# A graph-attention layer on 8 cores: one load for W and both vectors, another order of the first loads, and three of the first four blocks in plain fp32

**Profiler page.** The page is one execution under the profiler, slowest core; times in us unless marked ns, Lnnn a source line. Parts: engine busy times, 40 slices in busy tenths (PEclk is TensorE's granted clock), DMA queues, the critical chain, the costliest instruction groups (busy, mean ns, idle before and its releaser), DMA issues.

```text
span 226.4 us, 2663 instructions; the slowest of 8 cores (224.2 to 226.4 us)
## 1 busy us (share of the span) xinstructions
PE 207.8 (92%) x780; PEld 145.7 (64%) x780; DVE 187.2 (83%) x194; ACT 132.2 (58%) x310; POOL 147.1 (65%) x72
## 2 busy tenths in 40 slices
PE   5677898999999999999999999999999999999940
PEld 3525555576777767676767685858585858587730
DVE  0049999798989898989898989898989999790580
ACT  2059769756666666666666666666666672341460
POOL 0046866787878787777878786969695989900200
PEclk9699999999999999999999999999999999999996
DMA  3999999999999999574755465646554700000023
GB/s 72 215 374 317 323 337 319 336 338 328 321 341 342 319 326 295 203 216 159 194 178 198 173 192 181 194 171 189 172 205 163 203 9 0 3 0 0 0 93 103
DMA packets 14292, 45.84 MB, mean 202 GB/s; under 512 B 1856, under 2 KB 4416, under 8 KB 13376
## 3 DMA queue, kind: packets, MB, share of 16 engines
q1 hardware_dynamic: 14272, 45.62, 62.7%
HBM read 44.57 MB, written 1.05 MB: 201 GB/s over the span
## 4 chain that ended last, share of the span: by engine, by line
PE 78%; DMA 5%; DVE 4%; POOL 4%; SPq 3%; issue 2%; ACT 1%; POOLq 0%
PE acc L725 52%; PE acc L736 24%; DMA x_sb<-x 5%; POOL w_lo L391 4%; SPq L325 2%; DVE res L622 1%; DVE x_work L277 1%; PE sum_ps L774 1%; PE row_ps L774 1%; PE sum_ps L790 1%; DVE bn L650 1%; DVE sum_ps L582 1%; DVE w L551 1%; ACT res L518 0%; ACT w_hi L475 0%
## 5 line engine op out<-in xcount | busy, mean ns | idle before, releaser
L391 POOL TENSOR_TENSOR w_lo<-w,w_hi 128x1024 fp32r<-128x1024 f32 x48 | 114.6, 2395 | 37.0 <-ACT w_hi L475 24.3
L475 ACT CAST w_hi<-w 128x1024 fp32r<-128x1024 f32 x47 | 49.3, 1050 | 59.9 <-DVE w L551 59.9
L551 DVE SCALAR_TENSOR_TENSOR w<-row_ps,node_q,adj_sb 128x1024 f32<-128x1024 f32 x63 | 80.4, 1277 | 1.5 <-PE acc L736 1.5
L585 DVE SCALAR_TENSOR_TENSOR sum_ps<-w,node_v,sum_ps 128x1024 f32<-128x1024 f32 x63 | 80.6, 1279 | 0.1
L725 PE MATMUL acc<-w_hi,x_hi 128*128 128x512 f32 x192 | 57.7, 421 | 1.6 <-ACT w_hi L468 1.4
L736 PE MATMUL acc<-w,x_whole 128*128 128x512 f32 x128 | 57.7, 592 | 0.0
L725 PE MATMUL acc<-w_lo,x_hi 128*128 128x512 f32 x192 | 52.2, 394 | 2.8 <-POOL w_lo L391 2.8
L725 PE MATMUL acc<-w_hi,x_lo 128*128 128x512 f32 x192 | 51.3, 389 | 0.0
L725 PEld LDWEIGHTS acc<-w_hi,x_hi 128*128 128x128 f32 x192 | 35.6, 188 | 17.1 <-issue 11.0
L725 PEld LDWEIGHTS acc<-w_lo,x_hi 128*128 128x128 f32 x192 | 35.5, 188 | 12.6 <-POOL w_lo L391 5.6
L725 PEld LDWEIGHTS acc<-w_hi,x_lo 128*128 128x128 f32 x192 | 36.0, 188 | 7.6
(11 more groups left out here) (56 smaller groups left out, 73.8 us busy)
## 6 DMA issues: line engine op xcount, KB each, us to landing
adj_sb<-adj SPq DMA_DIRECT2D x64, 512.0 KB, 6.2
x_sb<-x SPq DMA_DIRECT2D x7, 1024.0 KB, 15.0
rows_t<-x_rows_t SPq DMA_DIRECT2D x2, 512.0 KB, 9.8
x_sb<-x SPq DMA_DIRECT2D x2, 512.0 KB, 10.1
res<-x_rows SPq DMA_DIRECT2D x1, 1024.0 KB, 22.9
out<-res SPq DMA_DIRECT2D x4, 256.0 KB, 2.3
w_nat<-W SPq DMA_DIRECT2D x1, 256.0 KB, 3.1
w_t<-W_t SPq DMA_DIRECT2D x1, 256.0 KB, 19.7
```

The lines of the kernel that those rows point to most:

```text
L391: nc.gpsimd.tensor_tensor(w_lo[:, b % RING, :], w[:, b % RING, :], w_hi[:, b % RING, :].bitcast(F32), ALU.subtract).then_inc(lo_ready, 1)
L475: nc.scalar.copy(w_hi[:, b % RING, :], w[:, b % RING, :]).then_inc(hi_ready, 1)
L551: nc.vector.scalar_tensor_tensor(w[:, b % RING, :], row_ps[:, :], node_q[:, b:b + 1], adj_block(b).bitcast(U32), ALU.max, ALU.min).then_in ...
L585: made = nc.vector.scalar_tensor_tensor(sum_ps[:, :], w[:, b % RING, :], v, sum_ps[:, :], ALU.mult, ALU.add)
```

**Old kernel.**

| what | value |
|---|---|
| time, median of 3 runs (lowest to highest) | 228.37 us (228.15 to 229.7) |
| the profiled execution's own time | 228.21 us |
| its span on the slowest core (core 5) | 226.4 us |
| TensorE busy | 207.8 us, 92% of the span |
| VectorE busy | 187.2 us, 83% |
| GpSimd busy | 147.1 us, 65% |
| ScalarE busy | 132.2 us, 58% |
| bytes moved | 45.84 MB, mean 202 GB/s |

**Reference program.**

```python
def _L0_gnn_ref(x, adj, W, a1, a2):
    h = x @ W.T
    src = h @ a1
    dst = h @ a2
    e = leaky_relu(src[:, None] + dst[None, :], negative_slope=0.2)
    e = where(adj == 0, -9e15, e)
    attention = softmax(e, axis=1)
    return attention @ h
out = layernorm(x + _L0_gnn_ref(x, adj, W, a1, a2), axis=-1)
# x: 8192 x 256 float32, adj: 8192 x 8192 int32, W: 256 x 256, a1 and a2: 256
```

**Modification.** W, a1 and a2 come as one array of 258 columns in one load. The first vector is made 2 columns wide instead of 128 and broadcast when it is used. The first x load is of 2 blocks, the next two end at blocks 4 and 8; W_t and the residual rows are loaded after adjacency block 44. Blocks 0 and 2 join the plain fp32 blocks. On VectorE the weights of blocks 1 and 2 come ahead of the sums of blocks 0 and 1, and VectorE scales x of blocks 2 and 3, which ScalarE did.

```diff
-X_ENDS = [4, 8] + list(range(16, BLOCKS + 1, 8))
+X_ENDS = [2, 4, 8] + list(range(16, BLOCKS + 1, 8))
+X_AFTER = {0: 1, 1: 2, 3: 3, **{8 + 4 * n: 4 + n for n in range(len(X_ENDS) - 4)}}
+LAST_LOADS = 44
-WHOLE = tuple(range(3, BLOCKS, 4))
+WHOLE = (0, 2, *range(3, BLOCKS, 4))
-X_DST_AT = {1: 2, 3: 3, **{first_block(m) - 8: m for m in STEADY}}
+SUMS_AT = {0: (), 1: (), 2: (0, 1), BLOCKS - 1: (BLOCKS - 2, BLOCKS - 1), **{b: (b - 1,) for b in range(3, BLOCKS - 1)}}
+X_DST_AT = {2: 2, 3: 3, **{first_block(m) - 8: m for m in STEADY}}
-SCALE_AT = {1: 1, 3: 2, 5: 3, **{first_block(m) - 4: m for m in STEADY}}
-X_HI_AT = {1: 1, 3: 2, 6: 3, **{first_block(m) - 2: m for m in STEADY}}
+SCALE_AT = {3: 2, 5: 3, **{first_block(m) - 4: m for m in STEADY}}
+X_HI_AT = {3: 2, 6: 3, **{first_block(m) - 2: m for m in STEADY}}
...
-        w_nat = sb("w_nat", [P, FK, F])
+        w_a = sb("w_a", [P, FK, F + 2])
-        a12 = sb("a12", [P, 2, FK])
-        src_vec = sb("src_vec", [P, FK, P])
+        src_vec = sb("src_vec", [P, FK, 2])
...
-            sp.dma_start(w_nat[:, :, :], W.rearrange("(o p) k -> p o k", p=P)).then_inc(weights_loaded, 16)
-            with nc.allow_non_contiguous_dma(reason="256 words each"):
-                for n, a in enumerate((a1, a2)):
-                    sp.dma_start(a12[:, n, :], a.rearrange("(o p) -> p o", p=P)).then_inc(weights_loaded, 16)
+            sp.dma_start(w_a[:, :, :], W_a.rearrange("(o p) k -> p o k", p=P)).then_inc(weights_loaded, 16)
...
             for b in range(ADJ_SLOTS):
                 load_adj(sp, b)
-                if b in (1, 3):
-                    load_x(sp, (b + 1) // 2)
-            sp.dma_start(w_t[:, :, :], W_t.rearrange("(k p) o -> p k o", p=P)).then_inc(w_t_loaded, 16)
-            sp.dma_start(res[:, :, :], x_rows_v).then_inc(res_loaded, 16)
+                if b in X_AFTER:
+                    load_x(sp, X_AFTER[b])
             for b in range(ADJ_SLOTS, BLOCKS):
                 sp.wait_ge(w_ready, b + 1 - ADJ_SLOTS)
                 load_adj(sp, b)
-                c = 3 + (b - ADJ_SLOTS) // 4
-                if b % 4 == 0 and c < len(X_ENDS):
-                    load_x(sp, c)
+                if b in X_AFTER:
+                    load_x(sp, X_AFTER[b])
+                if b == LAST_LOADS:
+                    sp.dma_start(w_t[:, :, :], W_t.rearrange("(k p) o -> p k o", p=P)).then_inc(w_t_loaded, 16)
+                    sp.dma_start(res[:, :, :], x_rows_v).then_inc(res_loaded, 16)
...
-                if r == 0 and b == 0:
-
-                    act.wait_ge(first_w_ready, 1)
-                    nc.scalar.copy(w_hi[:, 0, 0:BANK], w[:, 0, 0:BANK]).then_inc(first_hi_ready, 1)
-                    act.wait_ge(w_ready, 1)
-                    nc.scalar.copy(w_hi[:, 0, BANK:ROWS], w[:, 0, BANK:ROWS]).then_inc(hi_ready, 1)
-                elif b not in WHOLE:
+                if b not in WHOLE:
...
+        def vec_scale_x(dve, m):
+
+            dve.wait_ge(node_ready, m + 1)
+            for k, b in enumerate(batch(m)):
+                last = nc.vector.tensor_scalar(scaled_x(m, k, b), x_sb[:, b, :], node_v[:, b:b + 1], None, ALU.mult)
+            last.then_inc(x_scaled, 1)
+
         def vec_round(dve, r, link):
             for b in range(BLOCKS):
...
                 if r == 0 and b in X_DST_AT:
                     x_dst_product(dve, nc.vector, x_dst_vec, X_DST_AT[b])
-                if b >= 1:
-                    vec_sums(dve, r, b - 1)
-            vec_sums(dve, r, BLOCKS - 1)
+                for n in SUMS_AT[b]:
+                    vec_sums(dve, r, n)
+                if r == 0 and b == 1:
+                    vec_scale_x(dve, 1)
...
-                    last = nc.tensor.matmul(row_ps[:, at], src_vec[:, k, :], rows_t[:, k, at],
-                                            start=(k == 0), stop=(k == FK - 1))
+                    last = nc.tensor.matmul(row_ps[:, at], src_vec[:, k, 0:1].to_broadcast([P, P]),
+                                            rows_t[:, k, at], start=(k == 0), stop=(k == FK - 1))
...
             for h in halves:
+                if r == 0 and b == 0 and h == 0:
+                    pe.wait_ge(first_w_ready, 1)
+                else:
+                    pe.wait_ge(w_ready, r * BLOCKS + b + 1)
...
-                    last = nc.tensor.matmul(acc[:, 0, 0, k * P:(k + 1) * P], w_nat[:, o, k * P:(k + 1) * P],
-                                            a12[:, 0, o:o + 1].to_broadcast([P, P]), start=(o == 0),
+                    last = nc.tensor.matmul(acc[:, 0, 0, 2 * k:2 * k + 2], w_a[:, o, k * P:(k + 1) * P],
+                                            w_a[:, o, F:F + 1].to_broadcast([P, 2]), start=(o == 0),
                                             stop=(o == FK - 1))
```

More of the change, by code:

```diff
@@ L56 @@
 BATCHES = len(BATCH_ENDS)
-WHOLE = tuple(range(3, BLOCKS, 4))
+WHOLE = (0, 2, *range(3, BLOCKS, 4))
 PARTS = tuple(b for b in range(BLOCKS) if b not in WHOLE)
 WHOLE_SLOTS = 3
-assert all(b + 1 in BATCH_ENDS for b in WHOLE)
 FIRST_STEADY = 4
@@ L95, with gat_kernel @@
 assert TAIL < RING and TAIL < X_RING
-def gat_kernel(nc, x, adj, x_rows, x_rows_t, W, W_t, a1, a2, out):
+def gat_kernel(nc, x, adj, x_rows, x_rows_t, W_a, W_t, out):
     x_v = x.rearrange("(p b) f -> p b f", p=P)
@@ L181, in gat_kernel @@
         first_w_ready = sem("first_w_ready")
-        first_hi_ready = sem("first_hi_ready")
         lo_ready = sem("lo_ready")
@@ L245, in work, with parts_of, parted_before, part_work @@
             return x_work[:, m % X_SLOTS, 0:len(batch(m)), :]
-        def parted(m):
-            return sum(b not in WHOLE for b in batch(m))
+        def parts_of(m):
+            return [b for b in batch(m) if b not in WHOLE]
+        def parted_before(r, m):
+            has_parts = [n for n in range(BATCHES) if parts_of(n)]
+            return r * len(has_parts) + sum(n < m for n in has_parts)
+        def part_work(m):
+            first = parts_of(m)[0] - batch(m)[0]
+            return work(m)[:, first:first + len(parts_of(m)), :]
         def x_blocks(m):
@@ L254, in x_place @@
         def x_place(part, m):
-            at = batch(m)[0] % X_RING
-            return part[:, at:at + parted(m), :]
+            at = parts_of(m)[0] % X_RING
+            return part[:, at:at + len(parts_of(m)), :]
         def wait_nodes(eng, b):
@@ L263, in wait_x_lo, with wait_work_used @@
         def wait_x_lo(eng, r, m):
-            eng.wait_ge(x_lo_ready, r * BATCHES + m + 1)
+            eng.wait_ge(x_lo_ready, parted_before(r, m + 1))
         def wait_x_place(eng, r, m):
-            if made_before(r, batch(m)[-1], X_RING) > 0:
-                eng.wait_ge(block_done, made_before(r, batch(m)[-1], X_RING))
+            if made_before(r, parts_of(m)[-1], X_RING) > 0:
+                eng.wait_ge(block_done, made_before(r, parts_of(m)[-1], X_RING))
+        def wait_work_used(eng, r, m):
+            if parts_of(m):
+                wait_x_lo(eng, r, m)
+            elif r == 0:
+                eng.wait_ge(dots_step, m + 1)
         def x_dst_product(eng, ops, made, m):
@@ L275, in x_dst_product @@
             if m >= X_SLOTS:
-                wait_x_lo(eng, 0, m - X_SLOTS)
+                wait_work_used(eng, 0, m - X_SLOTS)
             ops.tensor_tensor(work(m), x_blocks(m), dst_vec[:, :].unsqueeze(1).broadcast_to([P, len(batch(m)), F]),
@@ L280, in pool_x_lo @@
         def pool_x_lo(pool, r, m):
-            pool.wait_ge(x_hi_ready, r * BATCHES + m + 1)
+            pool.wait_ge(x_hi_ready, parted_before(r, m + 1))
             wait_x_place(pool, r, m)
-            nc.gpsimd.tensor_tensor(x_place(x_lo, m), work(m)[:, 0:parted(m), :], x_place(x_hi, m).bitcast(F32),
+            nc.gpsimd.tensor_tensor(x_place(x_lo, m), part_work(m), x_place(x_hi, m).bitcast(F32),
                                     ALU.subtract).then_inc(x_lo_ready, 1)
@@ L434, in act_dst, with scaled_x @@
                 nc.scalar.activation(node_v[:, at], dst[:, at], ACT.Exp, scale=SLOPE).then_inc(node_ready, 1)
+        def scaled_x(m, k, b):
+            return x_whole[:, WHOLE.index(b) % WHOLE_SLOTS, :] if b in WHOLE else work(m)[:, k, :]
         def act_scale_x(act, r, m):
@@ L440, in act_scale_x @@
             elif m >= X_SLOTS:
-                wait_x_lo(act, r, m - X_SLOTS)
+                wait_work_used(act, r, m - X_SLOTS)
             for k, b in enumerate(batch(m)):
@@ L444, in act_scale_x @@
                     wait_x_whole_free(act, r, b)
-                    to = x_whole[:, WHOLE.index(b) % WHOLE_SLOTS, :]
-                else:
-                    to = work(m)[:, k, :]
+                to = scaled_x(m, k, b)
                 last = nc.scalar.activation(to, x_sb[:, b, :], ACT.Copy, scale=node_v[:, b:b + 1])
@@ L454, in act_x_hi @@
             wait_x_place(act, r, m)
-            nc.scalar.copy(x_place(x_hi, m), work(m)[:, 0:parted(m), :]).then_inc(x_hi_ready, 1)
+            nc.scalar.copy(x_place(x_hi, m), part_work(m)).then_inc(x_hi_ready, 1)
         def act_round(act, r):
```

(40 more changed lines are left out.)

**Effect.** Faster: a run takes 0.88% less time than it did.

| what | before | after |
|---|---|---|
| time, median of 6 runs each (lowest to highest) | 228.82 us (227.96 to 229.7) | 226.73 us (226.28 to 227.38) |
| ratio, 95% interval | 1 | 0.9912 (0.9886 to 0.9937) |
| span of the slowest core | 226.4 us | 224.8 us |
| first weights (block 0), mean of the 8 cores, latest core | 14.59, 15.52 us | 12.95, 13.41 us |
| weights of block 1, mean | 16.40 us | 15.53 us |

The kernel became 0.9% faster, about 2.0 us. The forecast was 3.8 us less. The measured time lies inside the range that was given, 222.3 to 227.2 us, near its upper end.

The account below looks back on a forecast made before the run. The prediction took TensorE as bound from about 40 us, VectorE before that to block 4's weights. Sum: 3.7 us earlier, 0.4 from VectorE, less 0.3 for leftover fp32: 3.8 us less, 224.6 us, range 222.3 to 227.2.

Parts of the forecast that it names:

- Where the kernel is bound: From about 40 us on TensorE is never short of work; the end moves by as much as block 4 starts earlier.
- First weights 3.7 us earlier: At the front, one load lets the turn begin near 4.2 us; first weights 15.5 us before, about 11.8 after.
- The low rate between 5 and 10 us: DMA engines 87% busy but moving only 164 GB/s, against 398 in the next stretch; blamed on two loads of single words.
- VectorE's work stays, plus 0.6 us of scaling: VectorE limits 15.52 to 29.82 us; its work stays plus two scalings (0.6 us); 0.4 us less in the sum.
- first weights ahead of sums keep TensorE fed: On VectorE before block 4, putting first weights ahead of sums keeps TensorE fed; no size of its own.
- GpSimd and VectorE: Before block 4, GpSimd makes two low parts fewer; the 2.82 us product may shrink by about a microsecond.
- Plain fp32 absorbed: Blocks 0 and 2 cost TensorE 2 x 0.95 us more, mostly absorbed where it idles; 0.3 us left over.
- The strongest way to the slower side: x and adjacency loads land no sooner, 1.9 us extra fp32 adds in full: 230.3 us; slower by over 1%, 0.06.

**Why the prediction missed.**

**Where the kernel is bound: right, but for one block.** The prediction said that from about 40 us on TensorE is never short of work, and that the end moves by as much as block 4 starts earlier. On the slowest core block 4's weights came 1.39 us earlier (29.82 to 28.43) and the span fell by 1.6. It is block 5 that the end follows in every profiled execution, within 0.3 us: with VectorE's sums of blocks 0 and 1 alone put back in the changed kernel, block 4's weights came 1.2 us earlier than before, block 5's only 0.3, and the mean span fell by 0.2.

**First weights 3.7 us earlier: this step failed, mis-sized by a wrong reading.** It is the largest term of the forecast's sum: 15.5 us for the first weights before and 11.8 after. They came at 13.41 on the slowest core, 2.1 us earlier, 1.6 in the mean of the cores, and the next block's weights only 0.9 earlier. The turn itself began no later than forecast (3.79 us, with 4.2 expected), but the first adjacency block, expected about 3 us sooner, landed 1.9 us sooner on the slowest core (13.32 instead of 15.19). The low rate between 5 and 10 us was put down to the two loads of single words. With them gone the stretch still moved 164 GB/s; the difference lies before 5 us (161 GB/s against 63), and by 15 us the two kernels had moved the same 3.1 MB. In the kernel before the single words took at most 3% of the DMA engines' time in any microsecond between 5 and 10 us. What keeps the rate low there isn't shown by these runs. On the slowest core TensorE then stood idle from 8.0 to 11.7 us, its clock fell to the 1.2 GHz level, and the second half of the row factors took 3.42 us instead of 1.98, which gave back 1.4 us of an arrival that was 2.3 us earlier (11.69 against 13.95). On the other cores the first half ran long, 2.6 to 3.8 us against 1.9 to 2.9 before. With the new loads alone the kernel took 0.9907 of before, 2.1 us less, and not 3.7.

**VectorE's work stays, plus 0.6 us of scaling, and first weights ahead of sums keep TensorE fed: this step failed too.** Its total, 0.4 us less, was near (from block 1's weights to block 4's 12.4 us before, 11.9 after, means of the cores), but by luck: it is the rest of a gain and a loss. The gain is larger: with blocks 0 and 2 made plain and nothing else changed that stretch took 10.1 us, since the two early products with x, 2.82 and 2.33 us on the slowest core before, took 1.21 to 1.23 on seven of the eight cores. The loss is the new order on VectorE, which the prediction counted as free. Block 2's weights now stand ahead of the product and wait for their adjacency block (0.90 us on the slowest core, 0.5 to 1.5 on all), and the product behind them meets GpSimd's low part of block 1 (2.01 us). With loads and plain blocks as changed and VectorE's old order the stretch took 10.6 us and the kernel 0.9861 of before (0.9820 to 0.9902), 225.98 us against 229.25.

So the main cause of the measured outcome: the new loads alone gave a ratio of 0.9907 (0.9873 to 0.9940) and the plain blocks alone 0.9958 (0.9929 to 0.9987). Both together, with VectorE's old order, gave 0.9861, or 3.2 us; the new order on VectorE took about 1.2 us of that back, which leaves the 0.9912 of the change. The intervals of 0.9861 and 0.9912 overlap a little, but the mean of the cores' spans is 222.4 to 223.1 us in the four timed runs with the old order and 223.7 to 224.7 in the six of the change, and block 4's weights, at 25.94 and 27.46 us in the mean of the cores, say the same. It is the order as a whole (place of the product, of the sums, and the scaling on VectorE) that was put back in that run; with the sums alone put back the kernel took 0.9934 and block 4's weights did not move. How the loss divides between product and scaling wasn't tried.

**GpSimd and VectorE: the mechanism was seen, but not followed.** The prediction noted that the product of 2.82 us may shrink with two low parts fewer. In the eight traces, over all cores, a product or a scaling begins within a low part 92 times, and each time it ends 0.15 to 1.09 us after that part does: the product of the changed kernel at 22.42, GpSimd's part at 21.34. The weights and the sums of whole blocks, which touch PSUM, take 1.27 to 1.29 us whatever GpSimd does. The Trainium skill, "SBUF — State Buffer", section "Who interferes with whom", says that a VectorE instruction with two SBUF inputs contends with a GpSimd instruction that reads SBUF, and that an instruction that finds the shared ports taken waits until the other is done rather than going slower. The traces agree: of the 2.01 us 0.93 pass until the low part has ended (20.41 to 21.34), and 1.08 are left for the work, where an undisturbed product takes 1.22.

**Plain fp32 absorbed: right here.** The prediction left 0.3 us of the 1.9 us of extra TensorE time in the sum. With the plain blocks alone block 5's weights came 1.8 us earlier and the span fell by 1.5 (means of the cores), so about 0.3 us was left. With blocks 0 and 2 split again the changed kernel took 1.0016 of before (0.9997 to 1.0035). The strongest way to the slower side, loads that land no sooner, did not come about: first weights were earlier on every core but by less than forecast.

**What to carry to other kernels.**

When an early instruction is moved on one engine, look at what it will run beside on the engine that shares its ports, and take the waits that kept them apart along. Here a wait tied to a split block was lost when the product moved to a plain one. Price a change of order by the trace of the other engine too, not by the instruction's own time. And follow an earlier load through each later wait to the point where the bound engine is continuously busy before counting it; here 4.1 us at the turn were 2.1 at the first weights and 0.9 at the next.

**What the runs showed of the hardware that was not expected.**

- A scaling of 128x256 on VectorE, SBUF to SBUF with one scalar for each partition, was held up by GpSimd as the product is: two of them took 0.60 us alone and 2.74 beside a low part of 2.54 us.
- It works the other way too: with the plain blocks alone, on core 3, a low part of x on GpSimd that began 0.2 us after VectorE's product took 2.70 us, where 1.82 is usual.
- The cores don't get their first bytes at the same rate: in the changed kernel between 8 and 10 us core 5 got 151 GB/s and core 4 337; between 20 and 40 us both got 297 to 362. A piece of 2 KB took on average 150 to 250 ns on core 5 of the kernel before between 5 and 10 us, and 84 ns from 11 us on.
- The first weights of the 8 cores lie 2.0 and 3.0 us apart in the two profiled executions with loads of single words and at most 1.3 in the six without.
